# A mixture-of-experts stage moved out of a pipelined loop: chosen rows sorted into DRAM lists and computed in 159 blocks

## What was changed

The experts leave the loop. In the loop each tile's normalised row (256 values, its row number, the gate's negated maximum, and the inverse of the gate's sum) is scattered eight times into a DRAM list per expert, at positions that a TensorE prefix sum gives. After the loop a small table says for each of 159 blocks which expert and which 128 list rows it takes; each block is loaded, transposed, put through its expert, scaled and added in DRAM to one of four accumulators by an indirect transfer. Four final steps sum the accumulators. The first 128 rows of each list and three accumulators are zeroed near the start. All turns now follow the one list `ORDER`, without expert steps. (Renamed semaphores are left out below.)

```diff
+NBLK = (TOKENS * K8 + E * (P - 1)) // P
+NX = 6
+NACC = 4
+ORDER = ["kv", "trm", "lg", "trb", "qc", "kt", "qup0", "bc", "pos", "qup1", "xp", "z", "conv0", "sc0",
+         "sc1", "rc0", "conv1", "conv2", "rc1", "decay", "pt0", "conv3", "cth", "pt1", "xh", "pv", "scan", "ln1",
+         "scanT", "so", "ln3", "wide", "ao", "ln2"]
...
@@ sync engine
             load(0)
+            sp.wait_ge(s_pad, 2)
+            sp.dma_start(rows.rearrange("(e r) n -> r e n", e=E)[0:P],
+                         y_out[:].rearrange("p a n -> p (a n)")[:, 0:ROW].unsqueeze(1).to_broadcast([P, E, ROW]))\
+                .then_inc(s_row0, 16)
...
+            for a in range(1, NACC):
+                sp.dma_start(acc[a].rearrange("(p j) d -> p j d", p=P),
+                             y_out[:, 0:1, :].to_broadcast([P, ACC_ROWS // P, D])).then_inc(s_wmoe, 16)
...
+            sp.wait_ge(s_scat, T * K8 * 16)
+            sp.wait_ge(tab_done, 2)
+            for b in range(NBLK):
+                reuse(sp, y_copied, 2 * (b - NX + 1))
+                at = sp.value_load(blk_row[0:1, b:b + 1], min_val=0, max_val=E * REGION - P)
+                sp.dma_start(xrow[:, b % NX, :], rows[bass.ds(at, P), :]).then_inc(s_xr[b % NX], 16)
+
+            for a in range(NACC):
+                sp.wait_ge(s_acc[a], 16 * len(range(a, NBLK, NACC)))
+            for c in range(FIN):
...
+                for a in range(NACC):
+                    sp.dma_start(fin[c % 2][a],
+                                 acc[a][0:TOKENS].rearrange("(p j) d -> p (j d)", p=P)[:, c * share:(c + 1) * share])\
+                        .then_inc(s_fin[c % 2], 16)
@@ tensor engine
-            def gate_up(g):
-                def run(t):
...
-                    for w, bank in zip((w1_sb, v1_sb), gate_up_banks(t, g)):
-                        for c in range(DC):
-                            ins = mm(bank[:, 0:GW], xnT[:, 2, c, :], w[:, c, g * GW:(g + 1) * GW],
-                                     start=(c == 0), stop=(c == DC - 1))
...
+            def block_T(b):
+                pe.wait_ge(s_xr[b % NX], 16 * (b // NX + 1))
+                reuse(pe, xt_copied, b - 1)
+                for c in range(DC):
+                    ins = nc.tensor.transpose(xt_bank[b % 2][:, c * P:(c + 1) * P],
+                                              xrow[:, b % NX, c * P:(c + 1) * P], ident)
+                ins.then_inc(xt_done, 1)
+
+            def block_gu(b):
+                expert_of[b] = pe.value_load(blk_e[0:1, b:b + 1], min_val=0, max_val=E - 1)
+                pe.wait_ge(xt_copied, b + 1)
+                reuse(pe, h_done, b - 1)
+                for c in range(DC):
+                    ins = mm(gu_bank[b % 2][:, 0:GATE_W], xT[:, b % 2, c, :],
+                             wgu_sb[:, c, bass.ds(expert_of[b], 1), :].rearrange("p e n -> p (e n)"),
+                             start=(c == 0), stop=(c == DC - 1))
+                ins.then_inc(gu_done, 1)
+
+            def block_hT(b):
+                pe.wait_ge(h_done, b + 1)
+                reuse(pe, ht_copied, b - 1)
+                nc.tensor.transpose(ht_bank[b % 2][0:F, 0:P], h[:, b % 2, :], ident).then_inc(ht_done, 1)
+
+            def block_down(b):
+                pe.wait_ge(ht_copied, b + 1)
+                reuse(pe, y_copied, 2 * (b - 1))
+                mm(y_bank[b % 2][:, 0:D], hT[:, b % 2, :],
+                   w2_sb[:, bass.ds(expert_of[b], 1), :].rearrange("p e n -> p (e n)"), start=True, stop=True)\
+                    .then_inc(down_done, 1)
...
+            for b in range(NBLK):
+                block_hT(b)
+                if b + 3 < NBLK:
+                    block_T(b + 3)
+                if b + 2 < NBLK:
+                    block_gu(b + 2)
+                block_down(b)
@@ scalar engine
+            def block_T(b):
...
+                fn(xT[:, b % 2, :, :], xt_bank[b % 2][:, 0:D], ACT.Copy).then_inc(xt_copied, 1)
+            def block_gu(b):
...
+                fn(g_th[:, b % 2, :], gu_bank[b % 2][:, 0:F], ACT.Tanh, scale=0.5).then_inc(gth_done, 1)
+                reuse(act, h_done, b - 1)
+                fn(e_w[:, b % 2:b % 2 + 1], gu_bank[b % 2][:, 2 * F:2 * F + 1], ACT.Exp,
+                   bias=xrow[:, b % NX, D + 1:D + 2]).then_inc(gth_done, 1)
+            def block_hT(b):
...
+                fn(hT[:, b % 2, :], ht_bank[b % 2][0:F, 0:P], ACT.Copy).then_inc(ht_copied, 1)
@@ gpsimd engine
-            def weigh(g):
...
+            def pos(t):
+                pool.wait_ge(idx_done, t + 1)
+                pool.wait_ge(row_done, t * 3 + 3)
+                pool.wait_ge(ln_out[2], t + 1)
...
+                for k in range(K8):
+                    gp.indirect_dma_start(out=rows, out_offset=bass.IndirectOffsetOnAxis(ap=idx8[:, k:k + 1], axis=0),
+                                          in_=row[:], in_offset=None).then_inc(s_scat, 16)
+
+            def accumulate(b):
+                a = b % NACC
+                pool.wait_ge(y_copied, 2 * (b + 1))
+                reuse(pool, s_acc[a], 16 * (b // NACC))
+                gp.indirect_dma_start(out=acc[a], out_offset=bass.IndirectOffsetOnAxis(ap=tok_sb[:, b:b + 1], axis=0),
+                                      in_=y_out[:, a, :], in_offset=None, compute_op=ALU.add).then_inc(s_acc[a], 16)
@@ vector engine
-            def gate_up(g):
...
+            def block_h(b):
+                dve.wait_ge(gth_done, b * 2 + 2)
+                v.scalar_tensor_tensor(gu[:, b % 2, :], g_th[:, b % 2, :], 1.0, gu_bank[b % 2][:, 0:F],
+                                       ALU.add, ALU.mult).then_inc(gu_prod, 1)
+                dve.wait_ge(gu_prod, b + 1)
+                reuse(dve, ht_done, b - 1)
+                v.scalar_tensor_tensor(h[:, b % 2, :], gu[:, b % 2, :], e_w[:, b % 2:b % 2 + 1],
+                                       gu_bank[b % 2][:, F:2 * F], ALU.mult, ALU.mult).then_inc(h_done, 1)
+
+            def block_y(b):
+                a = b % NACC
+                dve.wait_ge(s_xr[b % NX], 16 * (b // NX + 1))
+                v.copy_predicated(tok_sb[:, b:b + 1], valid[:, b:b + 1],
+                                  xrow[:, b % NX, D:D + 1].bitcast(U32)).then_inc(y_copied, 1)
+                dve.wait_ge(down_done, b + 1)
+                reuse(dve, s_acc[a], 16 * (b // NACC))
+                v.tensor_scalar(y_out[:, a, :], y_bank[b % 2][:, 0:D], xrow[:, b % NX, D + 2:D + 3], 0.5,
+                                ALU.mult, ALU.mult).then_inc(y_copied, 1)
```

More of the change, by code:

```diff
@@ L45 @@
 E, K8, F = 32, 8, 96
[L46 to L49, removed]
+TOKENS = B * L
+REGION = TOKENS
+ROW = D + 4
+NBLK = (TOKENS * K8 + E * (P - 1)) // P
+NX = 6
+NACC = 4
+ACC_ROWS = TOKENS + P
+FIN = 4
+GATE_W = 2 * F + 1
 NEG = -1e30
@@ L56 @@
           ("cos_qT", L), ("sin_qT", L), ("cos_k", R), ("sin_k", R), ("half", 1),
-          ("one", 1)]
+          ("one", 1), ("before", P), ("all", P)]
+MOE_TABLES = [("block", NBLK), ("slot", NBLK), ("upto_e", E), ("limits", TOKENS // P), ("first_row", 1),
+              ("row_of", 1), ("expert", 1), ("lane", 1)]
 PARAMS = [("dt_bias", NH), ("a_log", NH), ("d_skip", DI), ("norm_w", XC), ("conv_w", CH * TAPS), ("conv_b", CH)]
@@ L101, in constants @@
     put("one", 1.0)
+    put("before", p[:, None] < p[None, :])
+    put("all", 1.0)
     key_tables = np.concatenate(rope(np.arange(NKC * KEYS)), 1).astype(np.float32)
@@ L125, with moe_tables, put @@
-LAST_ORDER = ["kv", "trm", "lg", "gu0", "gu1", "tr0"]
-LAST_ORDER += [f"{step}{g - back}" for g in range(2, G) for step, back in (("gu", 0), ("tr", 1), ("dn", 2))]
-LAST_ORDER += [f"dn{G - 2}", f"tr{G - 1}", f"dn{G - 1}", "moe_out"]
+def moe_tables():
+    c, width = columns(MOE_TABLES)
+    out = np.zeros((P, width), np.float32)
+    p, blk, e = np.arange(P), np.arange(NBLK), np.arange(E)
+    def put(name, rows, values):
+        out[:rows, c[name][0]:c[name][1]] = values
+    put("block", P, blk[None, :])
+    put("slot", P, P * blk[None, :] - p[:, None])
+    put("upto_e", E, e[:, None] <= e[None, :])
+    put("limits", E, P * np.arange(TOKENS // P)[None, :])
+    put("first_row", E, e[:, None] * REGION + 1)
+    put("row_of", E, e[:, None] * REGION)
+    put("expert", E, e[:, None])
+    put("lane", P, p[:, None])
+    run0 = np.zeros((P, E), np.float32)
+    run0[0] = e * REGION + 1
+    ids = np.zeros((P, T + NBLK), np.uint32)
+    ids[:, :T] = p[:, None] + P * np.arange(T)[None, :]
+    ids[:, T:] = TOKENS + p[:, None]
+    return out, run0, ids
@@ L132, in build @@
     cc, cwidth = columns(CONSTS)
     pc, pwidth = columns(PARAMS)
+    mc, mwidth = columns(MOE_TABLES)
+    rows = nc.dram_tensor("expert_rows", (E * REGION, ROW), F32, kind="Internal").ap()
+    acc = [nc.dram_tensor(f"acc{a}", (ACC_ROWS, D), F32, kind="Internal").ap() for a in range(NACC)]
     with ExitStack() as ctx:
@@ L179, in build @@
         rstd = sb("rstd", [P, 4])
-        xn = sb("xn", [P, 3, D])
+        xn = sb("xn", [P, 2, D])
+        row = sb("row", [P, ROW])
         xnT = sb("xnT", [P, 3, DC, P])
```

(181 more changed lines are left out.)

241 lines of the change are left out of this document (104 added, 137 removed), and 3 rows, old and new, of the table ORDER.

## The program it belongs to

```python
x = x + cross_attention(layernorm(x), ctx, seg)    # 16 heads, keys within 8 of the row's seg id
x = x + state_space_scan(layernorm(x))             # in-projection, 4-tap conv, scan, gated norm, out-projection
x = x + moe(layernorm(x))

def moe(x):                                        # E = 32 experts, K = 8 chosen, F = 96
    scores = softmax(x @ wg.T)
    weights, idx = top_k(scores, 8)
    weights = weights / sum(weights)
    # for each of the 8 chosen experts e of a row:
    out_row += weights[e] * ((silu(x @ w1[e]) * (x @ v1[e])) @ w2[e])
```

## Where the time went without the edit

| what | value |
|---|---|
| time, median of 3 (range) | 1161.14 us (1157.91 to 1163.59) |
| span of the profiled execution | 1158.4 us |
| PE (TensorE matmul) busy | 1055.9 us, 91% |
| DVE (VectorE) busy | 816.6 us, 70% |
| ACT (ScalarE) busy | 426.6 us, 37% |
| POOL (GpSimd) busy | 272.7 us, 24% |
| chain that ended last, by engine | PE 49%, DVE 30%, issue 13%, ACT 6% |
| DMA | 27.43 MB, mean 24 GB/s |

### Its profile

How to read it: one execution, slowest core, us unless ns; L and a number is a source line. 1 busy time by engine, 2 the same in 40 slices (tenths; PEclk the granted TensorE clock), 3 DMA queues, 4 the chain that set the end, 5 groups by cost and what they waited for, 6 DMA issues and landing times.

```text
span 1158.4 us, 18065 instructions
## 1 busy us (share of the span) xinstructions
PE 1055.9 (91%) x5670; PEld 780.1 (67%) x5670; DVE 816.6 (70%) x1895; ACT 426.6 (37%) x1282; POOL 272.7 (24%) x293
## 2 busy tenths in 40 slices
PE   6677989989898999989899998989999898998998
PEld 5464767667676766767676675767667686766666
DVE  4476876958677695877869587785958778694732
ACT  1324352524425252342525244252523425252321
POOL 0103131221313123131312313131131313122221
PEclk9887999999999999999999999999999999999999
DMA  9330000000000000000000000000000000000000
GB/s 363 130 127 2 19 1 25 1 17 7 0 23 0 23 0 5 18 0 23 0 23 0 9 13 0 23 0 23 0 5 18 0 23 0 10 0 2 5 5 6
DMA packets 13254, 27.43 MB, mean 24 GB/s; under 512 B 3424, under 2 KB 9760, under 8 KB 12576
## 3 DMA queue, kind: packets, MB, share of 16 engines
q1 hardware_dynamic: 13216, 26.94, 6.6%
HBM read 24.84 MB, written 2.10 MB: 23 GB/s over the span
## 4 chain that ended last, share of the span: by engine, by line
PE 49%; DVE 30%; issue 13%; ACT 6%; DVEq 1%; POOL 1%; DMA 0%; ACTq 0%; SPq 0%; POOLq 0%
DVE q_rotary L1202 10%; PE ps_y L795 9%; DVE conv L1305 8%; PE ps_g L772 7%; PE ps_u L772 6%; PE ps L667 5%; ACT probs L893 3%; PE ps L658 3%; PE ps L728 3%; DVE gu L1373 2%; PE ps L743 2%; PE ps_t L785 2%; PE ps L609 2%; DVE probs L1218 2%; PE ps L633 1%
## 5 line engine op out<-in xcount | busy, mean ns | idle before, releaser
L1052 POOL TENSOR_TENSOR h<-gu,e_w 128x384 f32<-128x384 f32 x128 | 107.3, 839 | 507.6 <-DVE gu L1377 507.6
L772 PE MATMUL ps_g<-w_sb,xnT 128*128 128x384 f32 x480 | 185.4, 510 | 20.2 <-DVE gu L1377 19.2
L795 PE MATMUL ps_y<-w_sb,hT 128*128 128x256 f32 x768 | 191.3, 390 | 0.6 <-ACT hT L979 0.6
L772 PE MATMUL ps_u<-v_sb,xnT 128*128 128x384 f32 x480 | 174.4, 486 | 0.0
L795 PEld LDWEIGHTS ps_y<-w_sb,hT 128*128 128x128 f32 x768 | 143.4, 194 | 25.7 <-ACT hT L979 0.8
L972 ACT ACTIVATE g_th<-ps_g 128x384 f32<-128x384 f32 x120 | 58.2, 485 | 253.1 <-PE ps_u L772 253.1
L1202 DVE TENSOR_TENSOR q_rotary<-ps,c_sb 32x512 f32<-32x512 f32 (+1 forms) x192 | 133.0, 693 | 9.9 <-ACT qT L884 4.5
L772 PEld LDWEIGHTS ps_g<-w_sb,xnT 128*128 128x128 f32 x480 | 86.3, 196 | 76.4 <-DVE gu L1377 35.8
L772 PEld LDWEIGHTS ps_u<-v_sb,xnT 128*128 128x128 f32 x480 | 91.4, 190 | 64.0 <-issue 0.6
L1305 DVE SCALAR_TENSOR_TENSOR conv<-xpad,p_sb,conv 128x128 f32<-128x128 f32 (+1 forms) x288 | 132.6, 527 | 0.0
L1373 DVE SCALAR_TENSOR_TENSOR gu<-g_th,ps_g 128x384 f32<-128x384 f32 x120 | 66.0, 550 | 93.0 <-ACT g_th L972 92.5
(11 more groups left out here) (158 smaller groups left out, 1530.2 us busy)
## 6 DMA issues: line engine op xcount, KB each, us to landing
w_sb<-w SPq DMA_DIRECT2D x2, 3072.0 KB, 17.6
ctx_sb<-ctxT SPq DMA_DIRECT2D x16, 256.0 KB, 2.7
v_sb<-v SPq DMA_DIRECT2D x1, 3072.0 KB, 18.1
x_in<-xt SPq DMA_DIRECT2D x16, 128.0 KB, 2.1
x_res<-xt SPq DMA_DIRECT2D x16, 128.0 KB, 2.0
w_sb<-w_o SPq DMA_DIRECT2D x1, 2048.0 KB, 8.7
out<-x SPq DMA_DIRECT2D x16, 128.0 KB, 1.7
win_sb<-w_in SPq DMA_DIRECT2D x1, 1160.0 KB, 11.1
```

Of the source, the lines that this page charges most:

```text
L772: ins = mm(bank[:, 0:GW], xnT[:, 2, c, :], w[:, c, g * GW:(g + 1) * GW], start=(c == 0), stop=(c == DC - 1))
L795: ins = mm(ps_y[:, 0:D], hT[:, g % 2, c, :], w2_sb[:, g * GC + c, :], start=(g == 0 and c == 0), stop=(g == G - 1 and c == GC - 1))
L1052: gp.tensor_tensor(h[:, g % 2, :].rearrange("p (e f) -> p e f", e=EG), gu[:, g % 2, :].rearrange("p (e f) -> p e f", e=EG), e_w[:, g * EG: ...
```

## On the chip

The kernel now needs 21.6% more time.

The changed kernel takes 1411.24 us (median of 4, 1405.67 to 1416.08) against 1159.68 us (median of 4) for the kernel before: a ratio of 1.216, 95% interval 1.211 to 1.221. The forecast was 1295 us, range 1190 to 1430.

A forecast was written before the change was run, and what follows sets the result against it. Prediction: TensorE limits the old loop; without experts, VectorE's work and one stage's waits set the turn, then unhidden blocks follow. 1161 - 205 - 83 + 366 + 13 + 30 + 12 = 1294 us; predicted 1295, range 1190 to 1430.

The forecast's parts named there:

- the turn does not shrink to TensorE's remaining work: Loop: without experts TensorE keeps about 24 us a tile, but VectorE's work and one stage's waits keep a turn longer.
- after the loop comes work that nothing hides: After the loop: blocks add 366 us, block tables 13 and final sums about 30, with nothing running beside them.
- a turn takes 52 us: Loop: a turn without experts takes 52 us, from an early turn's 54.6, saving 14 x 14.5 = about 205 us.
- the last two turns, about 63 us each, become 35 and 8 us, and save 83: End of the loop: the last two turns, about 63 us each with experts, shrink to some 35 and 8, saving 83.
- 35 + 8 + 13 = 56: Between loop and blocks: the last two turns at some 35 and 8 us, plus 13 us for the block tables.
- 2.3 us a block, 366 us in all: Block stage after the loop: each block estimated at 2.3 us, adding 366 us in all.
- TensorE's 1.8 us of dense work a block: Block stage: three transposes, two products of 193 columns and a 0.50 us down product make 1.8 us of TensorE.
- The half microsecond added to it: Block stage: register reads, crossing four engines and the accumulating transfer's return within four blocks raise 1.8 to 2.3 us.
- Zeroing lists and accumulators: Near the start: zeroing the lists and accumulators ahead of the weights adds about 12 us.
- The final sums: End of the kernel: summing the accumulators over 8 MB adds about 30 us.
- two other reasons: Range's long side: eight scatters a tile could hold GpSimd's short norm steps; accumulating transfers may be slower than assumed.
- The forecast's way to a faster kernel: Whole kernel: turns at VectorE's about 44 us, blocks at TensorE's 1.8 to 1.9, ending near 1120 us; faster 0.12.

## Afterwards

### Why the prediction was right in direction and too low in size

**The main cause: the experts cost 182 us inside the loop and 437 us outside it.** With the expert work taken out of the kernel before, its span fell only from 1158.4 to 976.6 us, and a turn on average from 67.1 to 57.9 us: attention and scan alone fill nearly the same time. No engine is full in it; with experts and scatters left out of the changed kernel, the chain that ended last was 35% VectorE, 32% TensorE and 21% time in which the next engine waited for nothing that the profile shows. The dense experts used 39.2 us of TensorE a tile but lengthened each of the 14 turns that held them by 9.8 us. The changed kernel computes far fewer rows, 159 x 128 = 20,352 against 2048 x 32 = 65,536 row-expert pairs, but with nothing beside them: 367 us from the first block's transpose to the last accumulator (1006.1 to 1373.6 us), 40 us of final sums, 23 us from the last x2 to the first block. Those 431 us stand against 10 us (966.4 to 976.6 us) in the kernel without experts, and some 17 us come from the loop's order and scatters. The forecast said this in kind: the turn does not shrink to TensorE's remaining work, and after the loop comes work that nothing hides.

**Step that failed: "a turn takes 52 us".** It took 58.4 us. The 52 came from the one early turn without experts, 54.6 us, less 2.6 us for its one-off setup work. That turn was no model for the others. In the kernel before with its experts taken out it took 54.3 us, and the 14 turns behind it took 58.2 us each: they also hold a tile's gate, and their clock was 0.73 where the early turn had 0.81. What each of the two is worth no run separates. Whatever the setup was worth, the turns behind it were 3.9 us longer and not 2.6 us shorter.

What the runs do price is the clock. Without the experts TensorE idles in every turn, and the granted clock falls from 0.98 to 0.73, to 1.2 GHz for much of each turn; 16 score records then took 3.64 us, not 1.95. With 24 useless products a turn put into the waits, the clock rose to 0.96 and a turn fell to 54.2 us, the kernel from 1411 to 1351 us. So 4.2 us of the new turn's 58.4 are the clock. They are not simply 4.2 of the 6.4 us missed, since the early turn ran at 0.78 itself and the 54.6 us already held a part; that clock was there to read in the trace of before. The Trainium skill (TensorE: Matmul & The Clock Gate, "What's actually happening") says that "the default state is throttled, and activity releases the throttle"; the averages agree, 0.98 with the experts beside the loop and 0.73 without, but the release did not follow at once: TensorE was busy throughout from 364.1 to 374.1 us at 0.50. Scatters, positions and the new order of steps add nearly nothing to the 14 full turns: 58.3 us each, against 58.2 us in the old order without experts. The early turn itself grew, from 54.6 us before to 59.4 us in the changed kernel, with and without the scatters. It walks the common list there, and the zeroing of the accumulators runs in it (231 GB/s, not 68); which of the two it is stays open. Over 15 turns the loop saved 130.9 us, where 205 was forecast (14 turns of 14.5 us): 74 us short.

**Step that failed: "the last two turns, about 63 us each, become 35 and 8 us, and save 83".** In the kernel before, they took 89.1 us together from the last x1 to the end, not 126: a stretch of 63 us, cut by hand from the end of the trace, was taken for the length of each. After, from the last x1 to the first block, block tables included, it took 67.3 us where 35 + 8 + 13 = 56 was meant. Eight of the 67.3 are the scatters, which in the one turn without attention hold GpSimd ahead of a step on the chain (44.3 us with, 36.3 us without them). In the last 23.0 us it was again the scatters, of the last tile, and not the tables that came last: they held GpSimd from 991.6 to 1001.5 us and landed at 1003.0, and the tables had been ready at 999.1. Tables included, 21.8 us were saved and 70 forecast: 48 us short.

**Right in size, wrong in reason: "2.3 us a block, 366 us in all".** The stage took 367 us, 2.23 us a block. TensorE's 1.8 us of dense work a block was a little high: with plain transfers and one more buffer a block took 1.80 us with TensorE busy 90% of it, 1.62 us. The half microsecond added to it was given to register reads, crossings and the transfers' round trip, and that the sum came out right is luck. It was the ring of six buffers for loaded rows: with seven and nothing else changed a block took 1.89 us and the kernel 1360.8 us, 50 us less. Register reads and crossings stood in all these runs, so they fit within the 1.80 us. The accumulating transfers become the limit only then, 1.56 us each plus 0.30 us of issue. The Trainium skill (DMA: Bandwidth & Descriptors, "SWDGE vs HWDGE vs iDMA") says that only GpSimd can issue a transfer that accumulates, by which no other engine could take a share of them; no run here tried one.

**Smaller terms.** Zeroing lists and accumulators was put at 12 us and cost 0.4 us up to the first tile's x1 (62.9 to 63.3 us); what it cost in the early turn behind that is the open point above. The final sums were put at 30 us and took 40.3 us, since a chunk's loads begin only when the chunk that used their buffers before is stored. The ledger: 1294 + 74 (turns) + 48 (last turns and tables) + 1.5 (blocks) + 10 (final sums) - 12 (zeroing) - 2.6 (span against time) = 1413 us, against the measured span of 1413.9.

**The range.** The measured time lies in it, on the long side, but that side was wide for two other reasons. Scatters that hold GpSimd's short steps cost 8 us, in one turn. Slower accumulating transfers did not set the pace with six buffers. That the 74 and 48 us fell within the width left for these is luck.

**The forecast's way to a faster kernel** needed turns of 44 us and blocks at TensorE's pace. With both the added products and the seventh buffer the kernel took 1291 us, still 1.112 times the kernel before. What is left is mainly expert work that no longer overlaps the loop: from the last x1 to the end this kernel still took 1291.4 - 878.3 = 413.1 us, and the kernel before 89.1 us. That the same blocks would win if interleaved with the turns was not tried.

### What to carry to other kernels

The price of work in an overlapped loop is how much the loop shortens without it, not its busy time: here 9.8 us a turn for 39.2 us of TensorE, so doing less than a third of it, but alone after the loop, lost 22%. Before moving work off a busy TensorE, ask what the idle time left behind does to its clock, and what the remaining chain costs at the lower level. For a ring of buffers, count the time from a buffer's release to its next use in periods, and compare it with the load's landing time; one buffer more was worth 50 us.

### What the runs showed of the hardware that was not expected

- Adding 24 float32 products a turn to TensorE made the turn 4.2 us shorter (58.4 to 54.2 us), as the granted clock rose from 0.73 to 0.96 and TensorE's query products fell from 421 to 275 ns a record (median).
- The clock stayed at 0.50 from 364.1 to 374.1 us although TensorE was busy in all of it.
- An indirect transfer of 128 rows of 1 KB holds GpSimd 0.96 us when it writes and 1.56 us when it adds, with 0.30 us between two; the adding one lands 3.9 us after issue (median).
- Two engines that each had idle time (GpSimd 68%, TensorE 80% busy in 200 us of the block stage) hid a load that came late: it showed in TensorE's waits for loaded rows, 14.0 us in 200, and as VectorE's output coming late for GpSimd, 58.0 us.
